# A graph network's relational layer: a second picked tile in every fifth group, and the last chunk of each picked tile made on ScalarE

**Profile.** How to read it: one execution, slowest core, us unless ns; L and a number is a source line. 1 busy time by engine, 2 the same in 40 slices (tenths; PEclk the granted TensorE clock), 3 DMA queues, 4 the chain that set the end, 5 groups by cost and what they waited for, 6 DMA issues and landing times.

```text
span 1677.2 us, 28114 instructions
## 1 busy us (share of the span) xinstructions
PE 1314.4 (78%) x8020; PEld 777.2 (46%) x8020; DVE 1331.4 (79%) x2700; ACT 683.2 (41%) x1723; POOL 1208.4 (72%) x1276
## 2 busy tenths in 40 slices
PE   4277788887898998653888888888888888787886
PEld 2123233322233332332666656666666666565665
DVE  7668788877799999544999887888878877888784
ACT  3467778877722222344333223332323322333221
POOL 3377777777777777774777777777777777777774
PEclk9677799989999999755999998999999999999999
DMA  3333333333333333332332233222333223333231
GB/s 111 73 74 74 73 78 76 77 73 77 73 78 77 79 78 79 78 75 50 83 81 75 74 82 83 76 74 73 83 82 78 73 73 79 86 77 74 74 79 46
DMA packets 144215, 128.17 MB, mean 76 GB/s; under 512 B 54323, under 2 KB 122675, under 8 KB 144052
## 3 DMA queue, kind: packets, MB, share of 16 engines
q0 software_dynamic: 40192, 86.90, 21.9%
q1 hardware_dynamic: 103428, 39.31, 9.0%
q10 hardware_dynamic: 432, 0.07, 0.0%
HBM read 120.92 MB, written 5.22 MB: 75 GB/s over the span
## 4 chain that ended last, share of the span: by engine, by line
POOL 48%; issue 17%; DVE 4%; PE 2%; DMA 1%; DVEq 0%; ACT 0%; POOLq 0%; SPq 0%
POOL work L675 40%; POOL work L666 9%; DVE big L1173 2%; PE ps L1654 1%; DVE work L1130 1%; DMA work<-table,src_i 0%; PE ps L1791 0%; DVEq L1137 0%; PE ps L1613 0%; DVE keep L1119 0%; DVE big L1144 0%; DVE ps L1127 0%; PE ps L1602 0%; DMA out<-work 0%; PE ps L1620 0%
## 5 line engine op out<-in xcount | busy, mean ns | idle before, releaser
L675 POOL DMA_INDIRECT work<-table,src_i x706 | 669.9, 949 | 232.7 <-issue 215.0
L666 POOL DMA_INDIRECT work<-table,src_i x550 | 523.6, 952 | 212.7 <-issue 166.3
L1778 PE MATMUL ps<-keep,work 128*128 128x384 bf16 x2525 | 461.0, 330 | 47.9 <-DVE work L1404 47.8
L1778 PEld LDWEIGHTS ps<-keep,work 128*128 128x128 bf16 x2525 | 246.6, 102 | 205.8 <-DVE work L1404 67.9
L1654 PE MATMUL ps<-big 128*17 128x512 f32 x800 | 292.3, 619 | 32.1 <-DVE big L1173 32.0
L1791 PE MATMUL ps<-work 128*128 128x128 f32 x1616 | 223.5, 297 | 99.1 <-DMA work<-table,src_i 95.4
L1173 DVE SCALAR_TENSOR_TENSOR big<-ps,big 128x512 f32<-128x512 f32 x400 | 270.8, 741 | 0.1
L1791 PEld LDWEIGHTS ps<-work 128*128 128x128 f32 x1616 | 210.8, 209 | 124.1 <-issue 100.3
L1404 DVE TENSOR_TENSOR work<-selfs,ps 128x640 bf16<-128x640 int16 x250 | 197.9, 815 | 17.9 <-PE ps L1778 17.4
L1425 DVE TENSOR_TENSOR big<-big,ps 128x128 f32 x404 | 116.2, 288 | 113.6 <-PE ps L1791 73.1
L1404 DVE TENSOR_TENSOR work<-zl,ps 128x640 bf16<-128x640 int16 x255 | 199.0, 814 | 4.3 <-PE ps L1778 3.6
(11 more groups left out here) (189 smaller groups left out, 1367.0 us busy)
## 6 DMA issues: line engine op xcount, KB each, us to landing
work<-table,src_i POOLq DMA_INDIRECT x1256
typ_f<-typ_r SPq DMA_DIRECT2D x202, 64.0 KB
dstb<-dst_r SPq DMA_DIRECT2D x138, 64.0 KB
w_sb<-vtab SPq DMA_DIRECT2D x552, 1.0 KB
dstb<-src_r SPq DMA_DIRECT2D x101, 64.0 KB
table<-big SPq DMA_DIRECT2D x5, 360.0 KB, 3.8
out<-work SPq DMA_DIRECT2D x25, 64.0 KB
table<-keep SPq DMA_DIRECT2D x23, 64.0 KB
```

The source lines that it names most:

```text
L666: nc.gpsimd.indirect_dma_start(out=g0[:, gi % SL, t, :], out_offset=None, in_=table0, in_offset=bass.IndirectOffsetOnAxis(ap=src_i[:, tile ...
L675: nc.gpsimd.indirect_dma_start(out=g1[:, s, t, :], out_offset=None, in_=table1, in_offset=bass.IndirectOffsetOnAxis(ap=src_i[:, gi * G + t ...
L1778: last = mm(cols((6 + s % 2) * 512, 3 * D), ohx[:, c % OHS, j, :], split[:, b].rearrange("p k c -> p (k c)"), start=(b == 0), stop=(b == N ...
```

**Starting point.**

- median of three runs: 1680.53 us (1680.49 to 1683.48)
- profiled execution, its span: 1678.9 us, 1677.2 us
- busy: PE, DVE, ACT, POOL: 1314.4, 1331.4, 683.2, 1208.4 us
- relational gathers (POOL, L675): 706, the first about 780 us into the span, the last landed at about 1662.7 us
- 900 to 1500 us: DVE one-hot chunk, reduce of the picked tile, the two operations of an output block: 815, 558, 277 and 292 ns each
- 1100 to 1300 us: busy PE, DVE, ACT, POOL; granted clock: 165.1, 163.3, 60.8, 151.4 of 200 us; 0.96

**Task.**

```python
h = relu(layernorm(x))
x = x + attention_layer(h, edge_index, ...)        # first layer, 8 heads of 16
h = relu(layernorm(x))
W_rel = einsum('rb,bdf->rdf', w_comp, weight)      # 32 relations from 8 bases
agg = segment_sum(h[src] * norm, etype * n_nodes + dst)
out = einsum('rnd,rdf->nf', agg.reshape(32, n_nodes, 128), W_rel)
x = x + relu(out + h_bias + h @ loop_weight)
```

**Change tried.** Groups 2, 7, 12, ..., 97 (20 of them) get a second picked tile and gather 6. The tiles are numbered by q instead of by group. ScalarE makes the fifth chunk of every picked tile itself, with five Squares and one Relu, once TensorE is done with the chunk buffer; VectorE makes four. The source row of tile q is read until that is done, so its buffer's next transfer waits for it (`s_xa`). SyncE issues the transfers of types ahead of those of sources. ScalarE makes the copies of the next picked tile, then the types, then the last chunk. TensorE and VectorE take the second tile after the first, ahead of the group's sums.

```diff
@@ -20,6 +20,8 @@
 CB = 5
 NC = NB // CB
 CW = CB * P
+
+NV = NC - 1
 HF = C + 1
 ROWF = H * HF
 ROW0 = ROWF + H
@@ -35,6 +37,25 @@
 
 PICK = G - 1
 OHS = 3
+
+EVERY = 5
+
+
+def picked_tiles(gi):
+    return (PICK, PICK - 1) if gi % EVERY == 2 and gi + 1 < NG else (PICK,)
+
+
+def gathered_tiles(gi):
+    return G_LAST if gi + 1 == NG else G - len(picked_tiles(gi))
+
+
+
+PICKS = [(gi, t) for gi in range(NG) for t in picked_tiles(gi)]
+BEHIND = [sum(1 for g, t in PICKS if g <= gi) for gi in range(NG)]
+
+
+def picks_of(gi):
+    return [q for q, (g, t) in enumerate(PICKS) if g == gi] if gi < NG else []
 
 XT = 256
 CG = XT // S0
@@ -417,6 +438,8 @@
         s_bp = sem("s_bp")
         s_low = sem("s_low")
         s_xo = sem("s_xo")
+        s_xq = sem("s_xq")
+        s_xa = sem("s_xa")
         s_xm = sem("s_xm")
         s_xg = sem("s_xg")
         s_fp = sem("s_fp")
@@ -492,9 +515,8 @@
         def exists(gi):
             return gi < NG
 
-        def gathered(gi, nth):
-
-            return nth * (16 * PICK) if exists(gi + 1) else nth * (16 * PICK) - 16 * (PICK - G_LAST)
+        def gathered(gi):
+            return sum(16 * gathered_tiles(g) for g in range(gi % SL, gi + 1, SL))
 
         def gathered0(gi):
             return (gi // SL + 1) * 16 * G - (16 * (G - S_LAST) if gi == NS - 1 else 0)
@@ -591,20 +613,28 @@
                 sp.wait_ge(s_out, n * 16 + 16)
                 sp.sem_inc(s_ofree, 1)
 
-            def sources(gi, s):
-                if gi > 1:
-                    sp.wait_ge(s_srch, gi - 1)
-                sp.dma_start(srcb[:, s % 2, :], src_r[at(gi * G + PICK, 1), :].to_broadcast([P, P])).then_inc(got_r[s % 2], 16)
+            def sources(q):
+                gi, t = PICKS[q]
+                if q > 1:
+                    sp.wait_ge(s_srch, q - 1)
+                    sp.wait_ge(s_xa, q - 1)
+                sp.dma_start(srcb[:, q % 2, :], src_r[gi * G + t:gi * G + t + 1, :].to_broadcast([P, P])
+                             ).then_inc(got_r[q % 2], 16)
+
+            def types(gi):
                 if gi > 1:
                     sp.wait_ge(s_oeT, gi - 1)
                 for k in range(2):
                     tile = gi * G + k * 4
-                    sp.dma_start(typb[:, s % 2, k, :], typ_r[tile:tile + 4, :].unsqueeze(1).to_broadcast([4, R, P])
-                                 ).then_inc(got_t[s % 2], 16)
+                    sp.dma_start(typb[:, gi % 2, k, :], typ_r[tile:tile + 4, :].unsqueeze(1).to_broadcast([4, R, P])
+                                 ).then_inc(got_t[gi % 2], 16)
 
             def relational(gi, s, nth):
                 if exists(gi + 2):
-                    sources(gi + 2, s)
+                    types(gi + 2)
+                for q in picks_of(gi + 2):
+                    if q > 1:
+                        sources(q)
 
             def block_part(k, n):
                 if k == SL:
@@ -613,8 +643,9 @@
             sp.sem_inc(s_ofree, 1)
             with sp.If(general < 1):
                 sp.wait_ge(s_ohT, NS)
-                sources(0, 0)
-                sources(1, 1)
+                for k in range(2):
+                    sources(k)
+                    types(k)
                 groups(relational, block_part)
                 for n in LATE:
                     store(n)
@@ -671,7 +702,7 @@
             def gathers1(gi, s, nth):
                 if gi >= SL:
                     pool.wait_ge(s_agg1, gi - SL + 1)
-                for t in range(PICK if exists(gi + 1) else G_LAST):
+                for t in range(gathered_tiles(gi)):
                     nc.gpsimd.indirect_dma_start(
                         out=g1[:, s, t, :], out_offset=None, in_=table1,
                         in_offset=bass.IndirectOffsetOnAxis(ap=src_i[:, gi * G + t:gi * G + t + 1], axis=0),
@@ -904,15 +935,26 @@
                 nc.scalar.copy(split[:, c * CB:c * CB + CB, 1, :],
                                left[i % 2].rearrange("p (b c) -> p b c", b=CB)).then_inc(s_mid, 1)
 
-            def sources(gi, s, arrived):
-
-                act.wait_ge(got_r[s % 2], arrived * 16)
-                if gi > 1:
-                    act.wait_ge(s_xo, gi * NC - NC)
-                for c in range(NC):
-                    last = nc.scalar.activation(srcx[s % 2][:, c, :], srcb[:, s % 2, :], ACT.Identity, scale=-1.0,
+            def sources(q):
+
+                act.wait_ge(got_r[q % 2], 16 * (q // 2 + 1))
+                if q > 1:
+                    act.wait_ge(s_xo, (q - 1) * NV)
+                for c in range(NV):
+                    last = nc.scalar.activation(srcx[q % 2][:, c, :], srcb[:, q % 2, :], ACT.Identity, scale=-1.0,
                                                 bias=node_f[:, c * CB:c * CB + 1])
                 last.then_inc(s_srch, 1)
+
+            def last_chunk_of(q):
+
+                act.wait_ge(s_xm, q * NC + NC - OHS)
+                mine = ohx[:, (NC - 1) % OHS]
+                for j in range(CB):
+                    last = nc.scalar.activation(mine[:, j, :], srcb[:, q % 2, :], ACT.Square, scale=-1.0,
+                                                bias=node_f[:, NV * CB + j:NV * CB + j + 1])
+                last.then_inc(s_xq, 1)
+                act.wait_ge(s_xq, q + 1)
+                nc.scalar.activation(mine, mine, ACT.Relu, scale=-1.0, bias=1.0).then_inc(s_xa, 1)
 
             def types1(gi):
                 act.wait_ge(got_t[gi % 2], 32 * (gi // 2 + 1))
@@ -925,10 +967,12 @@
                 nc.scalar.activation(ohT[:], ohT[:], ACT.Relu, scale=-1.0, bias=1.0).then_inc(s_oeT, 1)
 
             def relational(gi, s, nth):
-                if exists(gi + 1):
-                    types1(gi + 1)
-                if exists(gi + 2):
-                    sources(gi + 2, s, nth * 2 + s // 2)
+                for k, q in enumerate(picks_of(gi + 1)):
+                    if q + 1 < len(PICKS):
+                        sources(q + 1)
+                    if k == 0:
+                        types1(gi + 1)
+                    last_chunk_of(q)
 
             with act.If(general < 1):
                 root(IN_LOOP + NC + 1, slice(0, 2))
@@ -959,9 +1003,10 @@
                 split_middle(3)
                 act.wait_ge(s_left, 7)
                 split_middle(4)
-                sources(0, 0, 1)
-                sources(1, 1, 1)
+                sources(0)
+                sources(1)
                 types1(0)
+                last_chunk_of(0)
                 groups(relational)
 
         @block.vector
@@ -1391,25 +1436,26 @@
                     in1=bank(5, G * B).rearrange("p (t b) -> p t b", t=G).unsqueeze(3).to_broadcast([P, G, B, W1]),
                     op=ALU.mult).then_inc(s_sel, 1)
 
-            def picks(gi, s, chunks):
+            def picks(q, chunks):
 
                 for c in chunks:
                     if c == 0:
-                        dve.wait_ge(s_srch, gi + 1)
+                        dve.wait_ge(s_srch, q + 1)
 
                     if c >= OHS:
-                        dve.wait_ge(s_xm, gi * NC + c - OHS + 1)
-                    elif gi and c < NC - OHS:
-                        dve.wait_ge(s_xm, gi * NC - NC + c + OHS + 1)
+                        dve.wait_ge(s_xm, q * NC + c - OHS + 1)
+                    elif q and c < NC - OHS:
+                        dve.wait_ge(s_xm, q * NC - NC + c + OHS + 1)
                     nc.vector.tensor_tensor(out=ohx[:, c % OHS],
-                                            in0=srcx[s % 2][:, c, :].unsqueeze(1).to_broadcast([P, CB, P]),
+                                            in0=srcx[q % 2][:, c, :].unsqueeze(1).to_broadcast([P, CB, P]),
                                             in1=block_p, op=ALU.is_equal).then_inc(s_xo, 1)
 
-            def picked(gi, s):
-
-                dve.wait_ge(s_xm, gi * NC + NC)
-                nc.vector.tensor_reduce(out=g1[:, s, PICK, :],
-                                        in_=bank(6 + s % 2, 3 * D).rearrange("p (k c) -> p c k", k=3), axis=AX.X,
+            def picked(q):
+
+                gi, t = PICKS[q]
+                dve.wait_ge(s_xm, q * NC + NC)
+                nc.vector.tensor_reduce(out=g1[:, gi % SL, t, :],
+                                        in_=bank(6 + q % 2, 3 * D).rearrange("p (k c) -> p c k", k=3), axis=AX.X,
                                         op=ALU.add).then_inc(s_xg, 1)
 
             def window1(gi, k):
@@ -1430,22 +1476,25 @@
             n1 = [[]]
 
             def relational(gi, s, nth):
-                after = (s + 1) % SL
-                if exists(gi + 1):
-                    picks(gi + 1, after, range(1))
+                of = picks_of(gi + 1)
+                if of:
+                    picks(of[0], range(1))
                     places1(gi + 1)
-                    picks(gi + 1, after, range(1, OHS))
+                    picks(of[0], range(1, OHS))
                 if gi:
                     n1[0].append(window1(gi - 1, 3))
                     add1(gi - 1, (s - 1) % SL, n1[0])
```

(41 more changed lines are left out.)

**Forecast.** A loop through the source-row buffers was to bound the relational phase: 890 us of turns, 122 for stores, 126 for second tiles and some 20 for block products, about 1158 in place of 880; 1958 us predicted, range 1885 to 2035.

**Outcome.** New time over old: 1.2018, so slower.

The changed kernel took 2018.92 us, the median of four runs (2018.21 to 2025.97), against 1680.51 us (1677.08 to 1683.48) before: a ratio of 1.2018, interval 1.1998 to 1.2039. It is 338 us slower.

What follows compares the result with a forecast made beforehand.

Steps and rivals of the forecast that it cites:

- The loop that it named: Relational phase: the next source-row transfer waits for Scalar's last chunk, nothing is prefetched; 100 groups at 8.9 us make 890 us.
- GpSimd as the bound before, and 25 us to be had at best: Relational phase: gathers at 1.25 us each set the time; 20 fewer would save 25 us if all else kept up.
- One turn of the loop, 8.3 to 9.3 us: Per group: row transfer, four copies, types, coefficients and second chunk, five Squares, Relu and hand-overs; say 8.9 us.
- the block products: Relational phase: block products in the way of the loop, some 20 us in all.
- The Relu over 640 columns: Scalar's Relu in the last chunk, after five Squares: some 0.65 us by estimate.
- the row, put at 3.06 us: Source-row transfer, from issue to Scalar's start: 3.06 us, perhaps a us less when it travels alone.
- The steps with a store: 23 steps where the row transfer also waits for chunk, reduce and output, store and type transfers: 5.3 us each, 122 us.
- The clock: TensorE: idle gaps may lower its clock and add more time; no size given.
- The second tiles: 20 double groups: the second tile goes round without types and coefficients, about 6.3 us each, 126 us.
- the base: The relational phase, the last 880 us, which the forecast's sum of about 1158 us was to replace.

**Why the prediction was right.**

The forecast was slower, 1958 us with a range to 2035; 2018.9 us were measured, 338 us more than before where 278 were forecast. The loop that it named took over. Several of its sizes were off, as said below, and partly against each other. A turn in what follows is the time from one reduce of a picked tile to the next.

**The main cause: the transfer of the source row came into the loop that sets the pace.** ScalarE runs its program in order. In the change it waits for the next tile's source row first, then makes the copies, then the types (one-hot matrices of the edge types) that TensorE's coefficients need, then the last chunk; and the row's buffer is free for its transfer only when the last chunk of the tile before the one at work is done. So a transfer of 2.8 to 3.8 us stood in nearly every turn. TensorE had work of its own for about as long, the last chunk, the sums and the next first chunk, and then stood idle, 2.60 us in the turn looked at and 236 us in all, until the types came; behind most stores it was more. With four row buffers and earlier transfers, and every piece of arithmetic left alone, the kernel took 1741.5 us: 277 of the 338 us went with that wait. Two parts of the change have to meet for all of it. With types made before copies and nothing else changed it took 1851.7 us; with the last chunk given back to VectorE, so that the buffer is free early, 1850.9; with both, 1720.5.

**GpSimd as the bound before, and 25 us to be had at best: nothing was had.** A gather took 945 ns as before and 20 were saved, but GpSimd waited 370.5 us for TensorE's sums. That GpSimd was the bound before is borne out by the kernel with ScalarE's chunk, four row buffers and one picked tile a group, which took the same 1677.3 us; that fewer gathers would have given 25 us no run shows.

**One turn of the loop, 8.3 to 9.3 us: the chain was right, the sum a little short.** The forecast added up transfer, copies, types, coefficients, a chunk, Squares and Relu. The commonest turn was 9.1 us, and the 82 ordinary ones, block products among them, took 9.3 on average; 8.9 and some 20 us in all for the block products had been taken, which is 13 us too little. The Relu over 640 columns took 0.74 us (0.65 estimated), and the row, put at 3.06 us and perhaps a us less when it travels alone, took 2.9 in the median. The Trainium skill, in "DMA: Bandwidth & Descriptors", section "Anatomy of one DMA — SWDGE (gpsimd) path", fits 2.0 us plus bytes over 436e3 for a transfer issued by GpSimd, which for 64 KB is an estimate of 2.15 us; GpSimd's relational gathers, 64 KB each, landed 2.6 us after their issue in the median of this trace, so they took longer than that. The source row is issued by SyncE, and took 2.8 to 3.8 us to ScalarE's start.

**The steps with a store: the delay was right, the count and the size were not.** The forecast let the row wait for a store in 23 steps. In the step looked at it was issued 5.06 us late where 5.3 were forecast. But 18 turns were long and not 23: for four of the stores the group after next is a double one, whose second row is queued ahead of the store, and the last store has no group behind it. With one picked tile everywhere 22 turns were long. And a long turn took 16.2 us and not 14.2. The one takes 26 us from the forecast, the other adds 37.

**The clock was named, but given no price.** The forecast said that idle gaps may lower TensorE's clock. TensorE stood idle 6.43 us in one turn behind a store, its granted clock went from 1.00 to 0.56, the 1.2 GHz level within the stretch's bounds, and 20 products then took 5.79 us against 3.41. Coefficients and the chunk behind them took 2.70 us to ScalarE's start against 1.48, and the end of the turn 1.67 against 1.08, so about 1.8 us, or 33 us in 18 such turns by an estimate from this one; it is most of the 37. With four row buffers the gaps were gone and the clock was 1.00 from 900 to 1600 us. The Trainium skill describes this pattern, bursts of matmuls parted by waits for data that each start at the lower clock, in "TensorE: Matmul & The Clock Gate", section "HAM oscillation — how this bites in real kernels"; the trace agrees, with 0.56 and 0.58 about the gap.

**The second tiles: 6.67 us at least and 7.1 on average, against 6.3 forecast.** They are the secondary cause, not the main one. With one picked tile everywhere and all else as changed, the kernel still took 1903.2 us; with four row buffers and no second tile 1677.3 us, the time of the kernel before, and with the second tiles 1741.5. So 64 us are the second tiles' own when nothing waits for rows: 20 turns of mostly 6.67 us, 136 us in all, for 25 us of gathers. The other turns, 7.84 us on average there against the 8.5 that the gathers of a group need, could hide the rest only in part.

**A slip in the base.** The forecast's sum put turns in the place of all 880 us of gathers, but before the change the turns from the first reduce to the last span 853; the ends of the phase stay on top. Between the 343.7 us by which the turns grew and the 278 forecast lie 66 us: 27 are this slip, 13 the ordinary turns, 10 the stores (37 less 26), and 16 the second tiles.

**What to carry to other kernels.**

When a second reader is added to a double buffer, redraw the loop from "buffer free" through the transfer to the next use: the two buffers here stopped prefetching as soon as the late reader and the next row's first reader stood back to back in one in-order engine. Put the work whose data are already there ahead of the work that waits for a transfer; two blocks changing places were worth 167 us here. A second unit of work in one group in five is priced by the engines' turn (6.67 us), not by the average busy share, and has to fit into what the slowest engine leaves over.

**What was not expected of the hardware.**

TensorE's lower clock came where the kernel was already late: a 6.43 us gap was followed by 6 us at 0.58, and the mean granted clock of the whole kernel fell from 0.91 to 0.878, while the kernels of 1741.5 and 1720.5 us (four row buffers; VectorE's chunk with types before copies), in which TensorE never waits over 2.2 us at a time, had 1.00 from 900 to 1600 us, higher than the 0.96 of the kernel before over the same stretch, where TensorE at times waits for gathers. After a store of 64 KB in the loop SyncE issued its next transfer 1.6 to 2.9 us later, in the kernel before and after alike, while the source row, 64 KB written from one row of 512 bytes to 128 partitions, took 2.8 to 3.8 us to its reader in the kernel after.
